# Two of nine weight matrices as high and low float32r parts, stationary, over split activations

**Profile.** One profiled execution on the slowest core, in us unless ns is written; L12 is line 12 of the kernel. 1 busy time (PEld: TensorE's weight loads), 2 busy tenths in 40 slices (PEclk: granted clock), 3 DMA queues, 4 the chain that ended last, 5 costly groups with the idle time before them and its releaser, 6 DMA issues.

```text
span 133.2 us, 4633 instructions
## 1 busy us (share of the span) xinstructions
PE 119.7 (90%) x2120; PEld 105.8 (79%) x2120; DVE 63.6 (48%) x145; ACT 38.1 (29%) x74; POOL 16.3 (12%) x46
## 2 busy tenths in 40 slices
PE   6799697999899979797989978999999999959992
PEld 2499696899798979697987655799998999827881
DVE  0542291394219721112859599301034678898031
ACT  3020000403510130000799384040001519964000
POOL 7201409940000000000000000000000160000000
PEclk9999999999999999999999999999999999999999
DMA  4999999999999999999999998844898300000012
GB/s 132 409 425 418 415 423 413 425 299 380 413 414 416 423 416 421 418 418 421 418 403 381 401 421 300 305 182 138 305 391 300 140 5 0 5 0 0 0 35 83
DMA packets 6422, 39.02 MB, mean 293 GB/s; under 512 B 1210, under 2 KB 1674, under 8 KB 1796
## 3 DMA queue, kind: packets, MB, share of 16 engines
q1 hardware_dynamic: 6100, 38.49, 73.2%
q10 hardware_dynamic: 304, 0.25, 0.7%
HBM read 38.34 MB, written 0.39 MB: 291 GB/s over the span
## 4 chain that ended last, share of the span: by engine, by line
issue 61%; DMA 10%; PE 9%; POOL 6%; ACT 5%; DVE 4%; POOLq 2%; SPq 2%; DVEq 0%
DMA cols_sb<-cols 10%; POOL hot L362 6%; PE aux L779 3%; PE aux L781 3%; PE aux L780 3%; ACT w_hi L381 3%; POOLq L61 2%; SPq L306 1%; ACT L447 1%; ACT q L406 1%; DVE q L500 1%; DVE xn L583 1%; DVE q L499 1%; DVE h_lo L692 0%; DVE w_lo L565 0%
## 5 line engine op out<-in xcount | busy, mean ns | idle before, releaser
L721 PE MATMUL acc<-xn,ring 128*64 128x96 f32 x512 | 22.8, 247 | 1.7 <-issue 1.7
L721 PE MATMUL acc<-k,ring 128*64 128x96 f32 x512 | 22.8, 247 | 1.4 <-issue 1.4
L721 PEld LDWEIGHTS acc<-xn,ring 128*64 128x64 f32 x512 | 21.7, 137 | 2.6 <-issue 2.5
L721 PEld LDWEIGHTS acc<-k,ring 128*64 128x64 f32 x512 | 21.7, 137 | 2.2 <-issue 2.1
L565 DVE TENSOR_TENSOR w_lo<-ring,w_hi 128x2048 fp32r<-128x2048 f32 x8 | 18.3, 2284 | 0.7 <-ACT w_hi L381 0.7
L381 ACT CAST w_hi<-ring 128x2048 fp32r<-128x2048 f32 x8 | 14.9, 1895 | 0.0
L721 PE MATMUL acc<-q,ring 128*64 128x96 f32 x256 | 11.8, 247 | 1.7 <-issue 1.7
L721 PE MATMUL acc<-xc,ring 128*64 128x96 f32 x256 | 11.4, 247 | 1.9 <-DVE q L500 1.3
L721 PEld LDWEIGHTS acc<-xc,ring 128*64 128x64 f32 x256 | 10.7, 137 | 2.6 <-issue 1.4
L721 PEld LDWEIGHTS acc<-q,ring 128*64 128x64 f32 x256 | 11.0, 137 | 2.2 <-issue 2.1
L367 POOL TENSOR_TENSOR rstd_n<-rscr_n,mhalf 96x1 f32<-96x1 f32 x1 | 2.5, 2547 | 77.8 <-DVE rscr_n L644 77.8
(11 more groups left out here) (153 smaller groups left out, 131.7 us busy)
## 6 DMA issues: line engine op xcount, KB each, us to landing
ring<-weights SPq DMA_DIRECT2D x36, 1024.0 KB, 10.4
x_sb<-xT SPq DMA_DIRECT2D x1, 240.0 KB, 3.1
out<-v2n_all SPq DMA_DIRECT2D x1, 192.0 KB, 2.1
out<-v2n_all SPq DMA_DIRECT2D x2, 96.0 KB, 1.7
x_sb<-xT ACTq DMA_DIRECT2D x1, 144.0 KB, 3.2
b_all<-b ACTq DMA_DIRECT2D x3, 32.0 KB
cols_sb<-cols SPq DMA_DIRECT2D x1, 56.0 KB, 12.7
ecol<-edge_cols SPq DMA_DIRECT2D x1, 18.0 KB, 12.0
```

The costliest lines, as they stand in the source:

```text
L721: last = nc.tensor.matmul(to[j:j + STRIP, first:first + N], w[:, j:j + STRIP], rhs, start=start, stop=stop)
```

**Timings so far.**

| | before |
|---|---|
| median of three runs | 134.94 us (134.84 to 136.32) |
| profiled execution | 134.96 us |
| its span | 133.2 us |
| TensorE (PE) busy | 119.7 us, 90% |
| VectorE (DVE) busy | 63.6 us, 48% |
| ScalarE (ACT) busy | 38.1 us, 29% |
| granted TensorE clock | 1.00 in every slice |
| transfers, 10 to 80 us | 379 to 419 GB/s |
| TensorE / VectorE / ScalarE busy, 50 to 60 us | 8.93 / 1.07 / 0.00 of 10 us |
| the same, 60 to 70 us | 8.77 / 5.54 / 5.80 |
| the same, 70 to 80 us | 9.04 / 8.37 / 7.41 |

**Reference program.**

```python
q = x @ wq.T + bq
k = x @ wk.T + bk
v = x @ wv.T + bv
q2 = (q @ wiq.T + biq).reshape(N, H, D).transpose(1, 0, 2)
k2 = (k @ wik.T + bik).reshape(N, H, D).transpose(1, 0, 2)
v2 = (v @ wiv.T + biv).reshape(N, H, D).transpose(1, 0, 2)
mask = _build_mask(edge_index, edge_type, edge_type_weights, x.dtype)
scores = jnp.einsum('hnd,hmd->hnm', q2, k2) * scale + mask[None]
attn = jax.nn.softmax(scores, axis=-1)
out = jnp.einsum('hnm,hmd->hnd', attn, v2)
...
return out @ wo.T + bo
```

**Change tried.** WIQ and WIK join the split matrices, but with the weights as the stationary side, 128 columns at a time. q, k and v are split into a high and a low float32r part that lie side by side. The high weights run over both parts (192 columns), the low weights over the high part (96 columns). Each output tile then has two sums, which are added with the bias: ScalarE adds the bias to the first, VectorE the second to that. The hidden layer's parts get the same layout.

```diff
+TWO_PART = (WIQ, WIK)
-SPLIT = [c for c in range(CHUNKS) if ORDER[c][0] in NATURAL]
+SPLIT = [c for c in range(CHUNKS) if ORDER[c][0] in NATURAL + TWO_PART]
...
+        q_parts = sb("q_parts", [P, KT, 2, N], F32R)
+        k_parts = sb("k_parts", [P, KT, 2, N], F32R)
+        v_parts = sb("v_parts", [P, KT, 2, N], F32R)
+        h_parts = q_parts
+        with_bias = sb("with_bias", [P, 2, PER, N])
...
+        def two_sums(m, i):
+
+            return group_bank[m, i][:, 0:2 * PER * N].rearrange("p (t b n) -> p t b n", t=PER, b=2)
...  ScalarE
-            def value_hi(i):
-                act.wait_ge(evac, GROUPS.index((WV, i)) + 1)
-                act.copy(quad(v_hi, i), quad(v, i)).then_inc(v_hi_done, 1)
+            def add_bias(g):
+                m, i = GROUPS[g]
+                act.wait_ge(chunk_done, ORDER.index((m, i)) + 1)
+                if g >= 10:
+                    act.wait_ge(evac, g - 1)
+                row = {WIQ: 2, WIK: 3}[m]
+                for t in range(PER):
+                    last = act.activation(with_bias[:, g % 2, t], two_sums(m, i)[:, t, 0], ACT.Identity,
+                                          bias=bias[:, row, PER * i + t:PER * i + t + 1])
+                last.then_inc(biased, 1)
+
+            def high_part(parts, from_, i, group, done):
+                act.wait_ge(evac, GROUPS.index(group) + 1)
+                act.copy(quad(parts, i)[:, :, 0], quad(from_, i)).then_inc(done, 1)
...
+            high_part(q_parts, q, 0, (WQ, 1), q_hi_done)
+            high_part(q_parts, q, 1, (WQ, 3), q_hi_done)
             for i in range(3):
                 act.wait_ge(keys_done, i + 1)
                 act.copy(keys[:, 512 * i:512 * (i + 1)], aux[i][:, :]).then_inc(keys_out, 1)
...
+            high_part(k_parts, k, 0, (WK, 0), k_hi_done)
+            high_part(k_parts, k, 1, (WK, 1), k_hi_done)
...
-            value_hi(0)
-            value_hi(1)
+            high_part(v_parts, v, 0, (WV, 0), v_hi_done)
+            for c in range(12, 16):
+                split_hi(c)
+            high_part(v_parts, v, 1, (WV, 1), v_hi_done)
+            for c in range(16, 20):
+                split_hi(c)
+                add_bias(c - 8)
+            add_bias(12)
             softmax_exp(0)
             softmax_exp(1)
-            for c in range(20, 24):
-                split_hi(c)
+            add_bias(13)
+            split_hi(20)
+            add_bias(14)
+            split_hi(21)
+            add_bias(15)
+            split_hi(22)
+            split_hi(23)
             softmax_exp(2)
...  VectorE
-                if m == WQ:
+                if m in TWO_PART:
+
+                    dve.wait_ge(biased, GROUPS.index((m, i)) - 7)
+                    dve.tensor_tensor(to, with_bias[:, (GROUPS.index((m, i))) % 2], two_sums(m, i)[:, :, 1], ALU.add)\
+                        .then_inc(evac, 1)
+                elif m == WQ:
...
+            def low_part(parts, from_, i, made, done):
+                dve.wait_ge(made, i + 1)
+                dve.tensor_tensor(quad(parts, i)[:, :, 1], quad(from_, i), quad(parts, i)[:, :, 0].bitcast(F32),
+                                  ALU.subtract).then_inc(done, 1)
...
             build_mask()
+            split_lo(12)
+            split_lo(13)
             evacuate(7)
-            value_lo(1)
-            for g in range(8, 12):
-                evacuate(g)
+            split_lo(14)
+            split_lo(15)
+            low_part(v_parts, v, 1, v_hi_done, v_lo_done)
+            for c in range(16, 20):
+                evacuate(c - 8)
+                split_lo(c)
             evacuate(12)
             scores(0)
             scores(1)
             evacuate(13)
             normalise(0)
             normalise(1)
+            split_lo(20)
             evacuate(14)
-            split_lo(20)
+            split_lo(21)
             evacuate(15)
-            split_lo(21)
             scores(2)
             scores(3)
             split_lo(22)
...  TensorE
+            def two_part_chunk(c, parts, ready=nothing):
+
+
+                g = GROUPS.index(ORDER[c])
+                wait_for_bank(g)
+                pe.wait_ge(lo_done, SPLIT.index(c) + 1)
+                w_h, w_l = (w[:, parts_of(c)].rearrange("p a b -> p (a b)")
+                            .rearrange("p (t k j) -> p t k j", t=PER, k=KT) for w in (w_hi, w_lo))
+                for t in range(PER):
+                    to = group_bank[GROUPS[g]][:, 2 * N * t:2 * N * (t + 1)]
+                    for kt in range(KT):
+                        if t == 0:
+                            ready(kt)
+                        nc.tensor.matmul(to, w_h[:, t, kt], parts[:, kt].rearrange("p b n -> p (b n)"),
+                                         start=(kt == 0), stop=False)
+                        last = nc.tensor.matmul(to[:, 0:N], w_l[:, t, kt], parts[:, kt, 0], start=False,
+                                                stop=(kt == KT - 1))
+                last.then_inc(chunk_done, 1)
...
-            pair_chunk(12, q)
-            pair_chunk(13, q)
-            pair_chunk(14, k)
-            pair_chunk(15, k)
-            pair_chunk(16, q)
+            pe.wait_ge(q_lo_done, 2)
+            two_part_chunk(12, q_parts)
+            two_part_chunk(13, q_parts)
+            pe.wait_ge(k_lo_done, 2)
+            two_part_chunk(14, k_parts)
+            two_part_chunk(15, k_parts)
+            two_part_chunk(16, q_parts)
             pe.wait_ge(keys_out, 3)
             pe.wait_ge(evac, GROUPS.index((WIK, 1)) + 1)
             all_scores(0)
-            pair_chunk(17, q)
-            pair_chunk(18, k)
-            pair_chunk(19, k)
+            two_part_chunk(17, q_parts)
+            two_part_chunk(18, k_parts)
+            two_part_chunk(19, k_parts)
             pe.wait_ge(v_lo_done, 2)
             pe.wait_ge(evac, GROUPS.index((WIQ, 3)) + 1)
-            split_chunk(20, v_hi, v_lo, iv_bank[0])
+            split_chunk(20, v_parts, iv_bank[0])
             pe.wait_ge(evac, len(GROUPS))
             all_scores(1)
```

More of the change, by code:

```diff
@@ L186, in gnn_ffn_kernel @@
         evac = sem("evac")
+        biased = sem("biased")
         hi_done = sem("hi_done")
@@ L220, in gnn_ffn_kernel @@
         probT_out = sem("probT_out")
+        q_hi_done = sem("q_hi_done")
+        q_lo_done = sem("q_lo_done")
+        k_hi_done = sem("k_hi_done")
+        k_lo_done = sem("k_lo_done")
         v_hi_done = sem("v_hi_done")
@@ L410, in hidden_hi @@
                 act.wait_ge(weighed, h + 1)
-                act.copy(quad(h_hi, h), quad(hid, h)).then_inc(hid_hi, 1)
+                act.copy(quad(h_parts, h)[:, :, 0], quad(hid, h)).then_inc(hid_hi, 1)
+            high_part(q_parts, q, 0, (WQ, 1), q_hi_done)
+            high_part(q_parts, q, 1, (WQ, 3), q_hi_done)
             for i in range(3):
@@ L587, in _ @@
             evacuate(3)
+            low_part(q_parts, q, 0, q_hi_done, q_lo_done)
+            low_part(q_parts, q, 1, q_hi_done, q_lo_done)
             count_later()
             evacuate(4)
+            low_part(k_parts, k, 0, k_hi_done, k_lo_done)
             one_hot_sources()
@@ L595, in _ @@
             dve.tensor_tensor(x_sb[:, :, :], x_sb[:, :, :], column(late_cols[:, 0, :], KT), ALU.add).then_inc(xb_ready, 1)
+            low_part(k_parts, k, 1, k_hi_done, k_lo_done)
             evacuate(6)
-            value_lo(0)
+            low_part(v_parts, v, 0, v_hi_done, v_lo_done)
             dve.wait_ge(low_rows_ready, 1)
@@ L691, in hidden_lo @@
                 dve.wait_ge(hid_hi, h + 1)
-                dve.tensor_tensor(quad(h_lo, h), quad(hid, h), quad(h_hi, h).bitcast(F32), ALU.subtract)\
-                    .then_inc(hid_lo, 1)
+                dve.tensor_tensor(quad(h_parts, h)[:, :, 1], quad(hid, h), quad(h_parts, h)[:, :, 0].bitcast(F32),
+                                  ALU.subtract).then_inc(hid_lo, 1)
             gate_logits()
@@ L770, in group_chunk, with split_chunk @@
                 quad_chunk(c, quad_places(group_bank[m, h]), rhs, ready)
-            def split_chunk(c, hi, lo, to, first=0, end=HALF):
+            def two_part_chunk(c, parts, ready=nothing):
[14 more added lines that the diff above has]
+                last.then_inc(chunk_done, 1)
+            def split_chunk(c, parts, to, first=0, end=HALF):
                 m, kg, h = chunk_of(c)
@@ L778, in split_chunk @@
                     w_h, w_l = w_hi[:, parts_of(c), i, first:end], w_lo[:, parts_of(c), i, first:end]
-                    nc.tensor.matmul(out_, hi[:, kt], w_h, start=(m != W2 and kt == 0), stop=False)
-                    nc.tensor.matmul(out_, hi[:, kt], w_l, start=False, stop=False)
-                    last = nc.tensor.matmul(out_, lo[:, kt], w_h, start=False, stop=(kt == KT - 1))
+                    nc.tensor.matmul(out_, parts[:, kt, 0], w_h, start=(m != W2 and kt == 0), stop=False)
+                    nc.tensor.matmul(out_, parts[:, kt, 0], w_l, start=False, stop=False)
```

(11 more changed lines are left out.)

**After the run.** The edit cost 5.3% of the run time.

| | before | changed |
|---|---|---|
| all runs beside the prediction, us | 134.33, 134.84, 134.94, 136.32 | 141.82, 142.61, 169.07, 169.25 |
| ratio, undisturbed runs | 1 | 1.0526 (95%: 1.0379 to 1.0673) |
| profiled execution / its span, us | 134.96 / 133.2 | 142.61 / 140.9 |
| PE / DVE / ACT busy, us | 119.7 / 63.6 / 38.1 | 128.1 / 82.7 / 59.0 |

The kernel became slower, by 5% in the two runs whose mean granted clock was near that of before (0.988 against 1.00). The two runs near 169 us are set apart in that ratio because TensorE's mean granted clock was lower in them, 0.817 and 0.827; a second set of four runs of the same kernel gave 167.99 to 169.87 us throughout (ratio 1.245, 1.2353 to 1.2547).

What follows compares the result with a forecast made beforehand. The prediction took VectorE's chain of subtractions and evacuations, starting at the mask, to bound the stage up to the second scores, 3.5 us later; 134.9 + 3.5 = 138.4 us, range 136.4 to 143.5.

Steps and rivals of the forecast that it cites:

- TensorE gains 0.2 us a chunk: In the WIQ and WIK chunks, float32r products take some 2.4 us against 2.64; gain at best 0.2 each, 2 us in all.
- VectorE's chain sets the end of the stage, 3.5 us later: From the mask at 45.30 us, VectorE's work runs to 78.1; second half of the scores read near 79.1, before 75.58.
- TensorE waits for the first low part, and near 61 us for the evacuation of k2: In the stretch up to the second scores, TensorE loses its idle time and also waits at these two places; no size given.
- The stages behind follow at the same distance: After the second scores, later stages keep their distance, TensorE being full from 84 us on; the 3.5 us carries to the end.
- The heavier miss, 172 us if float32r ran in four passes: Float32r at 192 and 96 columns runs at float32's pace: 7.7 us a chunk, kernel about 172 us; chance one in five.

**Why the prediction was right or wrong.**

The forecast was slower, 138.4 us, with 136.4 to 143.5 as the range. The two runs with a mean clock of 0.988 gave 141.8 and 142.6 us; direction and range hold for them. The other two, and all four of a second set, took 168.0 to 169.9 us, outside the range. The reason given for the size fails in one step, TensorE's pace, and the clock was not thought of.

**The main cause.** At a mean clock of 0.988 the changed kernel took 142.2 us against 134.9, for three reasons. TensorE itself needs longer: a chunk of 32 products has 32 loads of 128 float32r weight columns, 0.11 us each, 3.57 us a chunk, so that the stage of eight chunks and the scores takes 29.6 us instead of 26.6. Its first product waits for the first low part and starts at 48.29 instead of 45.10 us. Together that is 6.2 us at the second half of the scores (81.76 against 75.58). The last 1.5 us is a fall of the clock near the end. With the first two subtractions moved ahead of the mask the kernel took 138.2 to 138.4 us at full clock; with TensorE's float32 strips put back and all the casts kept, 137.6 to 138.6.

**TensorE gains 0.2 us a chunk: wrong, and the step that failed.** The prediction carried the pace of 256 streamed columns (0.12 us) down to 192 and 96 and put a chunk at 2.4 us "with their loads". It took 3.57. The pace stops falling at the load: the spacing was 0.11 us behind 192 and behind 96 columns alike. With the low product left out, a product over 192 columns still took 0.117 us; with only 64 weight columns loaded, a pair fell from 0.22 to 0.15 us. In the kernel before, loads of 96 float32r columns lay hidden under 256 or 512 streamed ones, so its rows could not show it. The pace of before was misread too: 2.64 us is the distance of two evacuations with no pause of TensorE between them, and over the stage a chunk took 3.24 us on average (evacuations at 49.03 and, four chunks on, at 61.97). These pauses, 4.6 us of the stage, are gone in the changed kernel. Without that, the dearer chunks would have cost 7.4 us and not 3.0.

**VectorE's chain sets the end of the stage, 3.5 us later: nearly right in size, but not what set the end.** The work was counted rightly (sixteen subtractions of 2.285 us, busy time up by 19.1 us). With 64 of the 128 weight columns loaded, TensorE has about the pace that was forecast (2.3 us a chunk), and the second scores were read 3.0 us later than before (78.58 against 75.58); with the float32 strips and all the casts it was 2.05 us (77.63). In the changed kernel the chain waits for TensorE instead: 2.06 us of idle time ahead of the second scores, evacuations 3.57 us apart. With seven of the eight subtractions left out, the one run at a mean clock of 0.988 took 142.05 us, as much as with them. That the measured time still lies inside the range is in part luck: the end of the stage was set by TensorE, whose change the forecast had booked as a gain.

**TensorE waits for the first low part, and near 61 us for the evacuation of k2: half right.** The first wait was 2.46 us. Its second price, the clock, was not in the prediction. The other wait did not come in the changed kernel, where TensorE was the later one; it came only where TensorE was quicker: 2.5 us with half of the weight columns, 2.8 without the low product, 0.7 with the float32 strips.

**The stages behind follow at the same distance: right up to W2.** The delay was 6.2 us at the second scores and at the first attention sum. The last 1.5 us came from a fall of the clock to 0.50 behind TensorE's 1.5 us wait for the hidden layer's low part, which the prediction did not have. Without the idle time ahead of WIQ, one run had this fall and took 140.0 us, and three had a mean clock of 1.0 and took 138.2 to 138.4.

**The heavier miss, 172 us if float32r ran in four passes: near in size for some runs, not by that mechanism.** Six of the eight runs of the changed kernel took 168.0 to 169.9 us, but a product costs one load there too. In the one that was profiled the granted clock was 0.50, that is 1.2 instead of 2.4 GHz, from 48 us to about 105, and the evacuations stood 6.83 us apart (64.21 and 71.04); eight chunks at 3.26 us more each make 26 us, and 142.2 and 26 are 168. It fell right behind the 2.5 us in which TensorE waited for the first low part. On one chip, the kernel with this wait took 168 to 170 us in four of four runs, and without it 138.2 to 140.0 in four of four. So on that chip the fall goes with the wait. That the wait alone is not enough is shown too: two runs of the same kernel kept their clock behind it (mean 0.988), and so did all four with strips behind a wait of 2.20 us, while on the same chip three of four fell with the float32r products and seven subtractions left out. Why one run falls and another does not stays open.

**What to carry to other kernels.**

Count the weight loads beside the streamed columns: where a product streams fewer columns than its load takes time for, it costs the load, here 0.11 us for 128 float32r columns, and here a split into such products gained nothing. The split kept for WIV, tokens stationary and 512 weight columns streaming, makes the same three-term product in 0.23 us an instruction, 2.8 us a chunk of twelve, and hides its loads. And where new work is put ahead of TensorE, see that its first piece is ready when TensorE comes: moving two subtractions ahead of the mask was worth 2.6 us in the stage, and 30 us where the clock fell.

**What the runs showed of the hardware.**

A granted clock at half can last through a stretch in which TensorE is recorded as busy without a break. In the profiled run of the changed kernel at 169.87 us it stood at 0.50 from 50 to 104 us, with products over 192 and 96 columns and loads of 128 columns 0.21 us apart, and was 0.95 from 106 to 108 us, in the first chunk of WIV. With the low product left out, it fell at the same place but was back at 1.00 from 56 us on, while TensorE was busy too. The Trainium skill, "TensorE: Matmul & The Clock Gate", section "What's actually happening", says that "the default state is throttled, and activity releases the throttle". The falls behind idle time agree with the first half of that; the 54 us at 0.50 with TensorE recorded as busy all the time do not agree with the second. What tells the two kernels apart, and why the one with strips kept its clock behind a like wait, stays open.

In the kernel before, a chunk of float32 strips of 64 weight columns is 64 recorded products and as many recorded loads in 2.64 us, 0.041 us each. That is less than the distance of 0.05 to 0.06 us at which a load of 64 float32r columns followed another in the kernel with half of the columns (56.02 and 56.08 us, then 56.17 and 56.22). This comparison was only read from the traces; what makes the difference was not tried.
